# Attention's orders taken from a simulated walk in time, with a ring of 7 buffers and causal query blocks in the order 1, 3, 2, 4

**Profiler page.** How to read it: one execution, slowest core, us unless ns; L and a number is a source line. 1 busy time by engine, 2 the same in 40 slices (tenths; PEclk the granted TensorE clock), 3 DMA queues, 4 the chain that set the end, 5 groups by cost and what they waited for, 6 DMA issues and landing times.

```text
span 3648.2 us, 59278 instructions; the slowest of 8 cores (3610.4 to 3648.2 us)
## 1 busy us (share of the span) xinstructions
PE 3169.4 (87%) x24668; PEld 1420.0 (39%) x24668; DVE 1777.8 (49%) x3276; ACT 1977.2 (54%) x2327; POOL 56.6 (2%) x91
## 2 busy tenths in 40 slices
PE   6888879999988888979578888899998898898996
PEld 3333344444444434333233333444444433342333
DVE  5555495445633333326565555864456333332254
ACT  3888560000268989962158895500012798898621
POOL 0000000000000000000000000000000000000000
PEclk9999989999999999999789999899999999999777
DMA  6110024310011010023540011233100110101234
GB/s 150 25 28 28 17 39 81 65 24 1 1 26 26 23 28 22 22 53 76 149 114 25 25 28 31 52 58 58 24 1 3 27 29 19 35 16 34 38 67 121
DMA packets 80192, 153.86 MB, mean 42 GB/s; under 512 B 45330, under 2 KB 45458, under 8 KB 76084
## 3 DMA queue, kind: packets, MB, share of 16 engines
q0 software_dynamic: 10608, 78.80, 12.3%
q1 hardware_dynamic: 69316, 71.28, 6.6%
HBM read 209.94 MB, written 17.30 MB: 62 GB/s over the span
## 4 chain that ended last, share of the span: by engine, by line
PE 63%; DVE 19%; ACT 7%; DMA 6%; issue 4%; SPq 1%; DVEq 0%; ACTq 0%; POOLq 0%
PE ps L1034 21%; PE ps L855 13%; PE ps L915 12%; PE ps L876 6%; ACT pool L1327 5%; DVE pool L1614 2%; PE ps L824 2%; PE ps L1123 2%; DMA z<-pool 2%; PE ps L736 2%; DVE xres L1578 1%; DMA row_sums<-z 1%; DVE pool L1629 1%; DMA pool<-w_l1o 1%; DVE pool L1529 1%
## 5 line engine op out<-in xcount | busy, mean ns | idle before, releaser
L1327 ACT ACTIVATE pool<-ps,negc 128x1024 bf16<-128x1024 f32 (+3 forms) x1664 | 1674.7, 1071 | 321.4 <-PE ps L876 278.7
L915 PE MATMUL ps<-pool 64*128 64x512 bf16 (+3 forms) x6656 | 964.4, 375 | 40.0 <-DVE pool L1614 39.2
L855 PE MATMUL ps<-pool 64*128 64x512 bf16 (+1 forms) x5888 | 824.4, 341 | 125.3 <-DVE pool L1533 39.2
L1034 PE MATMUL ps<-pool 128*128 128x512 bf16 x4096 | 906.4, 381 | 12.3 <-DVE xres L1775 12.3
L876 PE MATMUL ps<-pool 64*128 64x512 bf16 (+3 forms) x3328 | 631.1, 375 | 94.8 <-ACT pool L1327 86.4
L1034 PEld LDWEIGHTS ps<-pool 128*128 128x128 bf16 x4096 | 396.7, 98 | 501.8 <-issue 24.1
L1775 DVE SCALAR_TENSOR_TENSOR xres<-ps,w,xres 128x512 f32<-128x512 f32 x512 | 378.7, 750 | 387.0 <-PE ps L1034 386.9
L855 PEld LDWEIGHTS ps<-pool 64*128 64x128 bf16 x5888 | 284.4, 96 | 440.1 <-issue 82.9
L915 PEld LDWEIGHTS ps<-pool 64*128 64x128 bf16 x6656 | 310.2, 96 | 335.7 <-DVE pool L1614 65.6
L1267 ACT ACTIVATE lnv<-mv,cst 128x2 f32<-128x2 f32 x48 | 14.5, 303 | 690.8 <-DVE mv L1470 690.8
L876 PEld LDWEIGHTS ps<-pool 64*128 64x128 bf16 x3328 | 165.0, 95 | 421.7 <-ACT pool L1327 305.7
(11 more groups left out here) (181 smaller groups left out, 1901.2 us busy)
## 6 DMA issues: line engine op xcount, KB each, us to landing
pool<-row_sums SPq DMA_DIRECT2D x256, 128.0 KB, 2.9
pool<-w_exp POOLq DMA_DIRECT2D x16, 2048.0 KB, 16.4
xres<-x SPq DMA_DIRECT2D x16, 1024.0 KB, 9.7
out<-xres SPq DMA_DIRECT2D x16, 1024.0 KB, 7.0
pool<-w_l1qk POOLq DMA_DIRECT2D x16, 512.0 KB, 5.2
pool<-w_l0o POOLq DMA_DIRECT2D x2, 2048.0 KB, 15.7
z<-pool SPq DMA_DIRECT2D x256, 2.0 KB, 1.7
pool<-w_l1v POOLq DMA_DIRECT2D x8, 512.0 KB, 5.3
```

The source lines that it names most:

```text
L855: ins = pe.go(pe.e.matmul(out, lhsT, rhs, start=j % (2 * m) == 0, stop=j % (2 * m) == 2 * m - 1, tile_position=(64 * half, 0)))
L915: ins = pe.go(pe.e.matmul(self.bank(4 + h, w, c0), self.pl(self.vbuf(pair) + kt * VT + (hp % 2) * 192 + h * 64, 128, 64 * q, 64 * q + 64), ...
L1034: ins = pe.go(pe.e.matmul(self.bank(b), self.pl(P1 + c * 2048 + t * 128, 128), self.pl(self.EXPERT_AT[ex] + c * 1024 + nh * 512, 512), sta ...
L1327: ac.go(ac.e.activation(at[:, :, c0:512], src, AF.Exp, bias=self.negc[:, hp % 2:hp % 2 + 1], scale=1.0)).then_inc(self.t_ex[L].sem)
```

**Old kernel.**

| what | us |
|---|---|
| median of 3 runs (lowest, highest) | 3622.54 (3620.3, 3623.46) |
| profiled execution, its own time | 3649.69 |
| its span, slowest core | 3648.2 |
| spans of the 8 cores | 3610.4 to 3648.2 |
| PE busy | 3169.4 (87%) |
| ACT busy | 1977.2 (54%) |
| DVE busy | 1777.8 (49%) |
| exponentials of L1327, x1664 | 1674.7 busy, 321.4 idle before them |
| contexts of L915, x6656 | 964.4 busy, 40.0 idle before them |
| fill units of L855, x5888 | 824.4 busy, 125.3 idle before them |

**Task.**

```python
# layer 0
x = x + L0_attn(layernorm(x))      # low-rank q, k, v (256 wide), causal softmax, W_o
x = x + L0_ffn(layernorm(x))       # 8 dense experts of 1024x1024, gated at 0.1
# layer 1
x = x + L1_attn(layernorm(x))      # qkv, softmax over all 2048 keys, W_out, x added inside too
x = x + L1_ffn(layernorm(x))       # groups of 16, top 64 groups, attention among them

# an attention
scores = einsum('bqhd,bkhd->bhqk', Q, K) / sqrt(64)
attn = softmax(where(causal, scores, -inf))   # no mask in layer 1
out = einsum('bhqk,bkhd->bqhd', attn, V).reshape(B, S, 1024) @ W_o
```

**Change tried.**

`Plan` no longer lays out steps by the fixed rules; a new class `Walk` plays TensorE, ScalarE, VectorE and the DMA queue in nanoseconds and writes down, for each step, what TensorE does (`step_pe`) and what VectorE does (`step_dve`), and the order of the DMAs of the row sums (`sync_order`). The ring of exponential buffers goes from 6 to 7. The causal layer takes its query blocks as 0, 2, 1, 3. The projections' order changes: the norms stand ahead of the values' projections. The row sums of a block may be sent ahead of the inverses of the block before, with a semaphore for each of the two buffers, and a scaling is put as two halves.

```diff
-RING = 6
+RING = 7
...
-            for qb in range(4):
+            for qb in (0, 2, 1, 3) if causal else range(4):
...
     def projections(self, hp):
-        kq = [u for q in range(4) for u in self.units((("k", hp, q), ("q", hp, q)))]
...
+        kq = [(("k", hp, q), ("q", hp, q)) for q in range(4)]
...
+        return kq + [(("nk", hp, 0), ("nq", hp, 0)), (("nb", hp, 0),)] + v
...
-        for (hp, qb), e in self.last.items():
-            opened[(hp, qb + 1) if qb < 3 else (hp + 1, 0)] = e + 4
...
+class Walk:
+    def __init__(self, plan):
+        self.p = p = plan
+        self.urgent = 1
...
+    def scores(self):
...
+        start = max(self.act_t, end + 45)
+        if i >= RING:
+            start = max(start, self.ctx_end[i - RING] + 60)
...
+        self.act_t = start + int(170 + 830 * w)
+        self.exp_end[i] = start + int(290 + 830 * w)
...
+    def ctx_ready(self, sign):
...
+        at = max(self.exp_end[j], self.copied.get(g - 1, 0), self.out_of_bank[v])
...
+        return at + p.SEEN
...
+    def fill_ready(self):
...
+            if kind == "w":
+                block = p.block_no[(WOUT_SPLIT - 1, hp // 4)]
+                if block not in self.scaled:
+                    return None
+                at = max(at, self.scaled[block])
+            return at + p.SEEN
...
+    def do_copy(self, at, g):
+        self.note("copy", g)
+        at += 1225
...
+    def sync(self):
...
+                    self.sync_order.append(("sums", g))
+                    self.sp_t = max(self.sp_t, self.copied[g]) + 1100
+                    self.later.append((self.sp_t + 1800, "invert", g, 200))
...
+            self.sync_order.append(("inverses", k))
+            self.sp_t = max(self.sp_t, self.inverted[k]) + 2500
+            self.sp_t = max(self.sp_t, self.scaled[k - 1]) + 1100
+            if k < 31:
+                self.later.append((self.sp_t + 3100, "scale", 2 * k, 690))
...
+    def move(self):
+        self.run_dve(self.t)
+        p = self.p
+        at = self.score_ready()
+        if at is not None and at <= self.t:
+            return self.scores()
+        ahead = self.n_scores - 1 - min(self.todo)
+        options = []
+        for rank, sign in enumerate(self.signs()):
+            r = self.ctx_ready(sign)
+            if r is not None:
+                options.append((r, 0.5 + 0.1 * rank - (ahead >= self.urgent), "ctx", sign))
+        r = self.fill_ready()
+        if r is not None:
+            options.append((r, 0, "fill", None))
+        now = [o for o in options if o[0] <= self.t]
+        if now:
+            o = min(now, key=lambda o: o[1])
+            return self.ctx(o[3]) if o[2] == "ctx" else self.fill()
...
 class Core:
...
-        inv_lag, scale_lag = (5, 11) if L == 0 else (10, 18)
-        for i in range(plan.n + 16):
...
+        for i in range(plan.n):
+            for what, x, *part in plan.step_dve[i]:
+                if what == "out":
+                    self.dve_fill(dv, s, L, x)
+                elif what == "copy":
+                    self.dve_copy_contexts(dv, s, L, x)
+                elif what == "invert":
+                    self.dve_reciprocal(dv, s, L, x)
+                elif what == "scale":
+                    self.dve_scale(dv, s, L, x, part)
```

More of the change, by code:

```diff
@@ L113 @@
 WOUT_SPLIT = 6
-LAG = 1
-RING = 6
+RING = 7
 VT = 384
@@ L174 @@
 class Plan:
+    UNIT = 213
+    SEEN = 55
     def __init__(self, causal, mm_k, mm_v):
@@ L192, in __init__ @@
         self.n = n
-        self.n_steps = n + 2
+        self.causal = causal
         self.last = {s[0:2]: i for i, s in enumerate(self.slots)}
+        self.blocks = list(self.last)
+        self.block_no = {b: g for g, b in enumerate(self.blocks)}
+        self.first = {}
+        for i, s in enumerate(self.slots):
+            self.first.setdefault(s[0], i)
         self.mm = {"k": mm_k, "v": mm_v, "w": WOUT_SPLIT}
@@ L197, in __init__ @@
         self.square_no = {}
-        self.guard_at = {}
-        self.fills = [[] for _ in range(self.n_steps)]
         self.early, self.init = [], []
-        self.contexts()
         if causal:
@@ L210, in __init__ @@
         self.init = [self.group((kind, 0, m)) for kind, m in order]
[L212 to L256, removed]
+        self.walk = Walk(self)
         self.n_groups = len(self.groups)
-        self.arrange()
     def group(self, g):
@@ L269, in units @@
         if kind in ("nk", "nb"):
-            return [(pair, 0, True, 0, 3.0 if kind == "nk" else 0.5)]
+            return [(pair, 0, True, 0)]
         m = self.mm[kind]
         n = 4 * m if kind == "v" else 2 * m
-        return [(pair, j, j == n - 1, self.part(kind, m, j),
-                 0.5 if kind == "v" else 1.0) for j in range(n)]
+        return [(pair, j, j == n - 1, self.part(kind, m, j)) for j in range(n)]
     @staticmethod
@@ L290, in outputs @@
-    def outputs(self):
[L291 to L308, removed]
-        for (hp, qb), e in self.last.items():
-            opened[(hp, qb + 1) if qb < 3 else (hp + 1, 0)] = e + 4
[L311 to L350, removed]
@@ L450, in events @@
         self.t_rc = two("reciprocals", 32, 32)
-        self.d_zr = two("dma_sums_spread", 64, 64, 16)
+        self.d_zr = [two(f"dma_sums_spread{j}", 32, 32, 16) for j in range(2)]
         self.d_rr = two("dma_recips_out", 32, 32, 16)
@@ L543, in exps @@
             return P5 + j * 1024
-        return (P1 + 14336 if L == 0 else P2 + 6144) + (j - 4) * 1024
+        if L == 1:
+            return P2 + 5120 + (j - 4) * 1024
+        return P1 + 14336 + (j - 4) * 1024 if j < 6 else P4 + 5120
     def cc(self, L, g):
@@ L554, in sp_row_sums @@
     def sp_row_sums(self, sp, s, L):
-        for g in range(32):
+        for what, g in self.plan[L].sync_order:
             z8 = self.z8[:, (g % 2) * 8:(g % 2) * 8 + 8]
-            cc = self.cc(L, g)
-            sums = (cc[64:65, 0:512], cc[0:1, 512:1024])
             rows = self.rows_d[g % 2]
-            sp.wait_ge(self.t_ce[L], s, g)
-            for h in range(2):
-                sp.dma(z8[64 * h:64 * h + 64], sums[h], self.d_zr[L])
+            if what == "sums":
+                cc = self.cc(L, g)
+                sums = (cc[64:65, 0:512], cc[0:1, 512:1024])
+                sp.wait_ge(self.t_ce[L], s, g)
+                for h in range(2):
+                    sp.dma(z8[64 * h:64 * h + 64], sums[h],
+                           self.d_zr[g % 2][L])
+                continue
             sp.wait_ge(self.t_rc[L], s, g)
@@ L755, in fill_ready @@
             pe.wait_ge(self.d_w0o if L == 0 else self.d_w1o, s, 0 if L == 0 else 3)
-            pe.wait_ge(self.t_cn[L], s, (WOUT_SPLIT - 1) * 4 + n // 4)
+            pe.wait_ge(self.t_cn[L], s,
+                       self.plan[L].block_no[(WOUT_SPLIT - 1, n // 4)])
     def fill_operands(self, L, g, c, h, p0, p1):
@@ L828, in pe_fill @@
     def pe_fill(self, pe, s, L, unit):
-        pair, j, end, part, _ = unit
+        pair, j, end, part = unit
         kind = pair[0][0]
@@ L901, in pe_contexts @@
             w = 512 - c0
-            pair, g = hp // 2, hp * 4 + qb
+            pair, g = hp // 2, plan.block_no[(hp, qb)]
             pe.wait_ge(self.s_ones, s, 2 * L + pair % 2)
@@ L930, in pe_attention @@
         self.pe_scores(pe, s, L, 0)
-        n_run = 0
-        for i in range(plan.n_steps):
+        n_run, side = 0, None
+        for i in range(plan.n):
             if i + 1 < plan.n:
                 self.pe_scores(pe, s, L, i + 1)
[L935 to L938, removed]
+            for what, x in plan.step_pe[i]:
+                if what == "fill":
+                    self.pe_fill(pe, s, L, x)
+                    continue
+                if side not in (None, x[0][1]):
                     pe.wait_ge(self.t_cx[L], s, n_run - 1)
-                self.pe_contexts(pe, s, L, run)
+                side = x[0][1]
+                self.pe_contexts(pe, s, L, x)
                 n_run += 1
-            for u in plan.fills[i][plan.ahead[i]:]:
-                self.pe_fill(pe, s, L, u)
         for g in plan.flush:
@@ L970, in wo2 @@
                     pe.wait_ge(self.t_ex[0], s, p0.n - 1)
-                pe.wait_ge(self.t_cn[0], s, 28 + t // 4)
+                pe.wait_ge(self.t_cn[0], s, p0.block_no[(7, t // 4)])
                 for c in range(WOUT_SPLIT, 8):
@@ L1105, in pe_groups @@
                     pe.wait_ge(self.s_brow, 0, 0)
-                    pe.wait_ge(self.t_cn[1], s, 28 + k // 4)
+                    pe.wait_ge(self.t_cn[1], s, p1.block_no[(7, k // 4)])
                     for c in range(WOUT_SPLIT, 8):
@@ L1607, in dve_fill, with dve_copy_contexts @@
             self.dve_norm_use(dv, s, L, g)
-    def dve_copy_contexts(self, dv, s, L, g, i):
+    def dve_copy_contexts(self, dv, s, L, g):
         if g >= 2:
             dv.wait_ge(self.t_cn[L], s, g - 2)
-        dv.wait_ge(self.t_cx[L], s, self.plan[L].group_of[i])
+        plan = self.plan[L]
```

(45 more changed lines are left out.)

273 lines of the change are left out of this document (265 added, 8 removed).

**Outcome.** The kernel now needs 3.5% less time.

| | median of the runs, us | ratio to before, 95% interval |
|---|---|---|
| before | 3623.0 | 1 |
| changed | 3497.6 | 0.9652 (0.9633 to 0.9671) |

The change takes 125 us. The page of the kernel after, on its slowest core (core 5), has these lines: the busy tenths in slices of 87 us, and then the costliest groups (busy, mean ns of one, idle before, releaser). The last two lines are the exponentials and the contexts of the kernel before on that same core.

What follows compares the result with a forecast made beforehand. Second-layer attention was taken as held by ScalarE's exponentials and TensorE's work at once. Idle taken back, 2 x 35 + 2 x 14 = 98 us, less about 15 for modelled-clock errors: 3622.5 - 83, about 3540 us, range 3470 to 3615.

Steps and rivals of the forecast that it cites:

- The split between the layers: Attention stages: some 35 us taken back in each second-layer stage, some 14 us in each first-layer stage, two stages each.
- a fixed four-step rule puts them there whether or not the copy is through: Block ends: fixed rule places contexts before VectorE's 1.23 us copy is done; TensorE stands 1.75 us, ScalarE 2.11 us.
- One more buffer gives ScalarE a step more: Ring of exponential buffers: one buffer more lets ScalarE go a step further before it must wait; no separate size.
- The first-layer term: Each first-layer attention stage: a fifth to a third of 56 us of ScalarE idle taken back, some 14 us.
- The second-layer term: Each second-layer attention stage: a third to a half of 88 us of waiting for scores taken back, some 35 us.
- The 14.31 us wait for the output weights stays: Output weights: the 14.31 us wait remains, as they may be asked for only after the last projection, which moves little.
- The way to the slower side: VectorE, in order, stands before copies if row sums come late: half a microsecond at 128 blocks, about 3680 us; slower 0.14.

**Why the prediction was right and where it was wrong.**

**The forecast of a faster kernel was right; the size was too small.** It said 3540 us (3470 to 3615) and the kernel took 3497.6 us: a gain of 125 us where 83 was forecast. That ScalarE's idle in the attention stages was there to be taken is what it had right. The split between the layers was wrong and the cause only partly right, and that the sum still came so near is in part luck, as the terms below show.

**The main cause of the measured outcome.** The gain is ScalarE no longer waiting in the attention stages (idle ahead of its exponentials 305 us before and 125 us after, core 5), and the largest part of it, 64 of the 113 us between the two traces on core 5, is in the first, causal layer's pairs of heads 0 to 6. Two things held it back, and for the whole of that gain both had to go. VectorE stood at the reciprocals and scalings of the row sums, which fixed lags (so many steps behind a block's end) had put ahead of their transfers (46.5 + 27.8 us in most of one stage). With it stood the eviction of the banks of the filler, the projections woven between the steps; the walk puts them later (18.0 + 21.2 us in the same stretch after). And the long block's contexts are held in one of two buffers until its row sums are back, over two short blocks in a row. With the block order alone in the old kernel the ratio was 1.002; with that order and only VectorE's two lags moved it was 0.993, with pairs 1 to 5 of the first sequence at 38.2 to 38.6 us instead of about 42.5; with the whole walk but the old block order 0.977, pairs 1 to 6 at 41.6 to 45.4 us; with both 0.965, at 37.0 to 40.5 us; and with the whole walk, the old order, and the division by the row sums left out so that nothing waits for their trip, about 0.960, at 37.1 to 37.7 us. So the order is worth 41 us under the walk and nothing under the old lags; the lags moved with the old order were not run.

**The mechanism was right about a place and wrong about the rule.** The prediction read one hole where a block of queries ends, 1.75 us on TensorE and 2.11 us on ScalarE, and gave its cause as "a fixed four-step rule puts them there whether or not the copy is through". The place was right: in pairs 0 to 6 of a second-layer stage 24 of the 52 us that ScalarE idled stood just behind such openings, and in the changed kernel none does (52 exponentials in 52.4 us over three block ends). The number of steps is not the cause: with no block opened before its fourth step, but the copy still expected to be done, the holes stayed away and the changed kernel became 32 us faster, not slower. Opening on a copy that isn't through was not put back alone; TensorE's waits for such copies were 36 us in the kernel before and 13 us after, too little for the 125 us. One hole with one visible releaser was taken for the rule's price: ahead of that copy in the very same timeline VectorE was busy with evictions and a scaling. Which part of the walk closes the holes (the copy's time, scores ahead of all else, or evictions in time) no run separates.

**"One more buffer gives ScalarE a step more" had the wrong sign.** Planned for six buffers the same walk took 22 us less: second-layer stages 582 us instead of 600, against first-layer ones 5 to 17 us longer.

**The first-layer term, 14 us a stage, was mis-sized: 46 to 53 us measured** (of them 29 to 35 in pairs 0 to 6, the rest mostly work moved out). It was a share of the 55.8 us of idle, and the diff's block order had no term at all in the sum. The rows to see it in were VectorE's own waits, which carried no weight because VectorE was half idle.

**The second-layer term, 35 us a stage, fits the stages (35 and 37 us) by luck.** About 17 us of each is pairs 0 to 6; the rest is 84 matmuls of output projection, 18 us, that now run after the stage. Across the kernel 288 such matmuls went out of the last pairs, and the time outside attention grew by 58 us. The prediction counted a shorter stage as a gain and had no term for work that is moved.

**"The 14.31 us wait for the output weights stays" was wrong by 9 us a sequence.** Contexts ahead of filler make the last projection late, the weights are requested when its norm bound is through, and TensorE then waited 24.0 us (14.8 before, on the same core). The same choice makes ScalarE wait 34 us in a second-layer stage for the next pair's guard, the bound that its exponentials need. These are given back inside the gain. With filler ahead of contexts both waits were absent from the stage, but TensorE then lost some 50 us of it where contexts in a row swap the array's row halves (13 us in the changed kernel, under 1 before), and the kernel was 27 us slower.

**The way to the slower side did not come.** VectorE standing at transfers and half a microsecond lost at each block was named as the risk of the walk; in the first layer it was the state of the kernel before. In the second layer the walk did bring part of it: VectorE stood at reciprocals and scalings for 127 us of a stage after (86.2 + 41.0) and 77 before (61.9 + 15.5). TensorE did not pay for it: its waits for the copies (10.7 to 3.1 us) and for the evictions of the projections' banks (19.3 to 0.2 us) fell even so.

What of the second layer's 17 us a stage comes from which rule of the walk stays open: priority, opening and ring all change its stages, in both directions, by 14 to 34 us, and no run put one of them alone into the old kernel. Stages of one and the same plan differed by up to 6 us between kernels.

**What to carry to other kernels.**

An engine that is half idle can still set the pace, by standing in order at something early while others wait for what lies behind it: read its own waits for transfers before trusting the releaser named on the busy engine, and ask who waits behind it, for such a wait costs nothing by itself. Where a result makes a slow round trip and a few buffers hold it, place the long pieces of work so that any stretch of as many pieces as there are buffers covers the trip; an order that does this shows its worth only after nearer waits are gone. And before a shorter stage is booked as a gain, count the instructions: work that left it comes back somewhere, here 58 of 73 us.

**What the runs showed of the hardware that was not expected.**

**Busy time falls while one instruction gets longer.** ScalarE's exponentials of the second layer went from a mean of 1.12 us to 1.174 us, and their busy time from 543.7 to 518.1 us. Back to back they start every 1.01 us (52 in 52.40 us, less the last one's 1.12, over 51) and overlap; where TensorE sets the pace they start every 1.06 us and still look unbroken (worked out alike from this row of the kernel before):

```profile
1199.50 9.60 ACT L1327 ACTIVATE pool<-ps,negc 128x1024 bf16<-128x1024 f32 x9 [0.56 <-PE ps L876]
```

So part of a wait hides in busy time, and "idle before" alone understates it. The Trainium skill ("Perfetto Trace Analysis", section "Optimizing Scalar/DVE Operations") says that the write acknowledgement at the end of such an instruction overlaps with the next one; the trace agrees, by 0.1 us and more.

**A change of the array's row half is not free without filler.** Two contexts in a row that swap the row halves, into the same banks, are kept apart by a semaphore. In one second-layer stage of the changed kernel the weight loads waited 105 times, 46.3 us. At 57 of these places no other matmul stood between, and there the next one started 0.44 us after the one before it instead of 0.216 us: 13 us lost. With filler ahead of contexts it was 216 places and 50 us. The old orders put other work in between: 9 waits, 1.9 us, nothing lost.

**The stall also costs afterwards.** Windows of the kernel after around the wait for the weights (busy PE, PEld, DVE, ACT, POOL, granted clock, DMA share, GB/s):

```profile
1500.00:1520.00 20.00, 0.00 (x0) 0.00 (x0) 0.00 (x0) 0.96 (x1) 1.58 (x3) 0.50 0.60 102
1520.00:1530.00 10.00, 7.61 (x46) 3.15 (x46) 0.40 (x1) 3.39 (x4) 1.05 (x2) 0.61 0.53 93
1530.00:1588.00 58.00, 57.53 (x518) 23.82 (x518) 18.48 (x30) 58.00 (x58) 1.06 (x2) 1.00 0.21 42
```

While TensorE stood, its granted clock was 0.50, the lower of the two levels (1.2 GHz); in the 10 us in which it resumed it was 0.61, and 1.00 in the 58 us from there on. At 0.61 a matmul took 0.165 us of busy time (46 in 7.61 us), at 1.00 it took 0.111 us (518 in 57.53 us).
